# Asking for the x rows ahead of the w1 rows in a gathered two-stage product

**Profiler page.** One profiled execution on the slowest core, in us unless ns is written; L12 is line 12 of the kernel. 1 busy time (PEld: TensorE's weight loads), 2 busy tenths in 40 slices (PEclk: granted clock), 3 DMA queues, 4 the chain that ended last, 5 costly groups with the idle time before them and its releaser, 6 DMA issues. The chain is left out here.

```text
span 92.2 us, 1846 instructions
## 1 busy us (share of the span) xinstructions
PE 74.9 (81%) x395; PEld 61.0 (66%) x396; DVE 41.0 (44%) x115; ACT 33.8 (37%) x62; POOL 60.9 (66%) x63
## 2 busy tenths in 40 slices
PE   0099749999998999999999999999999999093000
PEld 0043147888886888888888888888888887092000
DVE  2691378455495207990430739835933323000000
ACT  6100426058722225935043178269350431211000
POOL 7537787877877877787778778778778764315200
PEclk9999995699999999999999999999999999999655
DMA  1105997889899954370613426071432245030000
GB/s 42 44 0 149 331 304 225 263 278 382 208 377 407 404 222 139 105 222 20 231 36 121 146 89 199 7 227 50 192 84 73 62 172 210 36 121 21 15 0 0
DMA packets 5506, 14.32 MB, mean 155 GB/s; under 512 B 1361, under 2 KB 1905, under 8 KB 5489
## 3 DMA queue, kind: packets, MB, share of 16 engines
q0 software_dynamic: 3472, 8.69, 28.3%
q1 hardware_dynamic: 2016, 5.44, 17.3%
HBM read 10.45 MB, written 4.72 MB: 165 GB/s over the span
## 5 line engine op out<-in xcount | busy, mean ns | idle before, releaser
L717 PE MATMUL z_ps<-w_hi,u_hi 128*128 (+1 forms) x68 | 28.6, 420 | 0.4 <-DVE u_lo L577 0.4
L717 PE MATMUL z_ps<-w_hi,u_lo 128*128 (+1 forms) x68 | 27.0, 398 | 0.0
L717 PE MATMUL z_ps<-w_lo,u_hi 128*128 (+1 forms) x68 | 27.0, 397 | 0.0
L299 POOL DMA_INDIRECT w_rows<-w,w_index x18 | 19.7, 1092 | 7.9 <-issue 4.0
L290 POOL DMA_INDIRECT x_tile<-x,x_index x18 | 19.1, 1060 | 5.5 <-issue 5.2
L306 POOL DMA_INDIRECT out<-z_tile,x_index x17 | 17.4, 1021 | 8.0 <-issue 4.3
L690 PEld LDWEIGHTS u_ps<-block,x_tile 128*128 128x128 f32 x140 | 18.8, 196 | 4.2 <-DMA x_tile<-x,x_index 2.9
L577 DVE TENSOR_TENSOR u_lo<-u_ps,u_hi 128x512 fp32r<-128x512 f32 x17 | 11.7, 690 | 21.1 <-ACT u_hi L384 17.8
L690 PE MATMUL u_ps<-block,x_tile 128*128 128x128 f32 x140 | 19.0, 279 | 1.9 <-DMA x_tile<-x,x_index 1.9
L391 ACT COPY z_tile<-z_ps 128x512 f32<-128x512 f32 x17 | 10.0, 585 | 27.1 <-PE z_ps L717 26.9
L717 PEld LDWEIGHTS z_ps<-w_hi,u_lo 128*128 128x128 f32 x68 | 13.1, 192 | 2.8
(11 more groups left out here) (63 smaller groups left out, 27.8 us busy)
## 6 DMA issues: line engine op xcount, KB each, us to landing
w_raw<-w SPq DMA_DIRECT2D x8, 512.0 KB, 6.4
w_raw<-w SPq DMA_DIRECT2D x4, 256.0 KB, 4.0
w_rows<-w,w_index POOLq DMA_INDIRECT x18, 2.9
x_tile<-x,x_index POOLq DMA_INDIRECT x18, 3.7
out<-z_tile,x_index POOLq DMA_INDIRECT x17, 3.0
head_sb<-head SPq DMA_DIRECT2D x1, 110.0 KB, 2.0
const_sb<-const SPq DMA_DIRECT2D x1, 82.0 KB, 2.0
out<-z_tile,half_index POOLq DMA_INDIRECT x2, 2.4
```

The lines of the kernel that those rows point to most:

```text
L299: nc.gpsimd.indirect_dma_start(w1_rows[:, t % GROUP, :], None, w1, bass.IndirectOffsetOnAxis(ap=w1_index[:, t:t + 1], axis=0), bounds_chec ...
L717: last = nc.tensor.matmul(z_ps[r % 2][:], u[:, r % 2, c * P:(c + 1) * P], w[:, 0, at] if first else w[:, bass.ds(place, 1), at], start=(c ...
```

**Old kernel.**

| | before |
|---|---|
| median of 3 runs | 94.95 us (94.08 to 96.47) |
| span of the profiled execution | 92.2 us |
| TensorE matmul busy | 74.9 us (81%) |
| VectorE busy | 41.0 us (44%) |
| ScalarE busy | 33.8 us (37%) |
| GpSimd busy | 60.9 us (66%) |
| x gathers | 18, 1060 ns each on GpSimd, 3.7 us from issue to landing |
| w1 gathers | 18, 1092 ns each on GpSimd, 2.9 us from issue to landing |
| stores | 17, 1021 ns each on GpSimd |
| DMA share, 6.0 to 12.9 / 12.9 to 20 / 20 to 40 / 40 to 60 us | 0.65 / 0.83 / 0.79 / 0.36 |
| granted clock, same stretches | 1.00 / 0.76 / 1.00 / 1.00 |

**Reference program.**

```python
def reference(x, itok_B_3_7, itok_B_0_15, L0_cond_weight, L1_cond_weights):
    # x (64, 32, 512), L0 weight (8, 512, 512), L1 weights (16, 32, 32), all float32
    x = x + einsum('bsi,boi->bso', x, L0_cond_weight[itok_B_3_7])
    x = x + einsum('bct,bcd->bdt', x, L1_cond_weights[itok_B_0_15])
    return x
```

**Patch.** In each tile's pair of gathers the x gather is now issued first and the w1 gather second. On TensorE the sums for the x index are made ahead of the wait for `cond_at` and of the sums for the w1 index, and VectorE writes `x_index` ahead of `w1_index`. The 17 empty lines at the top of the file are gone too, so line numbers after the change are lower by 17.

```diff
             def step(t):
+                gather_x(t + GROUP)
                 gather_w1(t + GROUP)
-                gather_x(t + GROUP)
                 if t >= 1:
                     scatter(t - 1)
...
             pool.wait_ge(index_ready, 1)
+            gather_x(0)
+            pool.wait_ge(index_ready, 2)
             gather_w1(0)
-            pool.wait_ge(index_ready, 2)
-            gather_x(0)
             for t in range(1, GROUP):
+                gather_x(t)
                 gather_w1(t)
-                gather_x(t)
...
+            dve.wait_ge(batch_ready, 1)
+            v.tensor_scalar(x_index[:], batch_ps[:], float(CH), const_of(C_XROW, 1), ALU.mult,
+                            ALU.add).then_inc(index_ready, 1)
             dve.wait_ge(cond_ready, 1)
             v.tensor_scalar(w1_index[:], cond_ps[:], float(CH), const_of(C_WROW, 1), ALU.mult,
-                            ALU.add).then_inc(index_ready, 1)
-            dve.wait_ge(batch_ready, 1)
-            v.tensor_scalar(x_index[:], batch_ps[:], float(CH), const_of(C_XROW, 1), ALU.mult,
                             ALU.add).then_inc(index_ready, 1)
...
+            in_rows(batch_ps, batch_at, batch_ready)
             pe.wait_ge(cond_at_ready, 1)
             in_rows(cond_ps, cond_at, cond_ready)
-            in_rows(batch_ps, batch_at, batch_ready)
```

**Predicted.** The prediction took TensorE to bound the kernel after its start. Tile 4's delay swallows any start gain: 94.95 + 1.3 = 96.25, less an allowance of 0.15 for shorter queue waits, gives 96.1 us, range 94.4 to 97.9.

**Effect.** Run time went up by 4.0%.

With the x rows asked first the kernel takes 98.41 us (median; 97.56 to 99.33), the kernel before 95.61 us in the same comparison (94.08 to 96.47). The ratio is 1.0395, 95% interval 1.0295 to 1.0495: slower by about 4%. The ratios here are taken only from the executions within about 1.5% of the fastest of the same kernel, so they are not the quotients of the medians (here 1.029). Either way the new order is slower: each of its four times lies above each of the kernel before. The prediction had forecast slower by 1.2% and a range that ended at 97.9 us.

A forecast was written before the change was run, and what follows sets the result against it.

The forecast's parts named there:

- At the start x rows come sooner, 0 to 0.7 us gained: Tile 0's start: x rows land about 1.3 us sooner, but w1 rows and block follow, so only 0 to 0.7 us gained.
- The chain at tile 4 moves the end by 1.3 us: Tile 4: w1 rows, block, weight splits, low part of u have no slack; w1 asked later moves them 1.3 us or slightly more.
- After it TensorE is dense, so the end moves by the same amount: Behind tile 4's chain TensorE runs without gaps, so the end moves by the same 1.3 us, 94.95 to 96.25 us.
- 1.3 us slot: GpSimd's queue: each w1 gather is asked one slot later, each x gather one earlier; a slot is 1.31 us.

**Why the prediction was wrong: right in direction, too small by more than half.**

The main cause of the measured 4% is in the last two tiles, and the prediction did not look there. Exchanging the order of the two gathers for tile 17 alone, out of 18 tiles, makes the kernel 4.25% slower (interval 2.65 to 5.85%; 97.73 against 95.3 us by the medians), much as the whole change does (3.95%, 2.95 to 4.95%; 98.41 against 95.61 us). With the x rows first for all tiles except the last four the kernel takes the time of before (ratio 1.0012, 0.9952 to 1.0073). With tile 17's w1 rows later, TensorE's queue reaches a branch of about 4 us with less time in hand, TensorE stands idle longer ahead of the last tile, and the last tile then runs at a lower clock.

**"At the start x rows come sooner, 0 to 0.7 us gained": wrong in sign.** TensorE's first tile started at 14.24 us instead of 12.90. The w1 rows of tile 0, now asked second at 7.85 us, were used at 13.58, and the block still had to be made behind them. With the order changed for tile 0 alone and the second adapter's load as before, TensorE still started at 14.46 us, so the second place of the w1 rows is the cause. But this start hardly counts, and the prediction's sum had taken no gain from it: with the new order on tiles 0 to 3 alone, start at 14.07 us, the ratio was 1.0042 (0.9978 to 1.0106).

**"The chain at tile 4 moves the end by 1.3 us": mechanism seen, mis-sized, and not what moved the end.** The w1 rows of tile 4 were asked 0.87 us later (18.60 against 17.73) and used 0.56 later (24.53 against 23.97). Tile 3's second stage began 0.55 us later, at 28.70. At tile 15 0.33 us of it was left (67.83 against 67.50). The same chain (w1 rows, block, weight splits, low part of u) came once more where the last adapter's weights are split: tile 15's w1 rows were used 1.52 us later (64.96 against 63.44), and TensorE's second stage of tile 14 began 0.87 us later (69.18 against 68.31). The prediction did not count it. By itself it seems to cost little: with tile 17's gathers moved ahead of one store, TensorE waited 0.93 us at that place, and the kernel took 94.91 us against 95.3 before.

**"After it TensorE is dense, so the end moves by the same amount": the step that failed.** TensorE's matmuls were nearly dense, but the kernel also has a chain that this density hides. From about 15 us on GpSimd does not rest: its gathers and stores follow each other at 0.3 us distance up to tile 17, with one gap of 0.55. This is the chain, in numbers of the kernel before and after (the low part of u is what VectorE computes for stage 2 of the same tile):

| link | before | after |
|---|---|---|
| GpSimd asks for tile 17's w1 rows | 69.29 | 70.76 |
| VectorE uses them, having waited | 71.61 (1.08) | 73.21 (1.25) |
| VectorE ends the low part of u of tile 16 | 74.24 | 76.30 |
| TensorE's queue begins the branch ahead of the last tile | 75.5 | 77.6 |
| the branch takes | 4.10 | 3.98 |
| the last tile's stage 2 starts | 80.64 | 82.66 |
| it runs, first to last matmul start | 2.85 | 4.34 |

The 1.3 us slot that each w1 gather lost was there as predicted, but here it is paid in full, since VectorE was already waiting for these rows before the change. Between the block and the low part of u VectorE then stands 1.42 us before and 1.89 after. In the five profiled variants that ask for tile 17's w1 rows first this time is 1.40 to 1.43 us; in the four that ask for its x rows first and make the block at the usual place it is 1.66 to 1.89. Why it grew is not settled. TensorE's program needs the block of tile 17 and the low part of u of tile 16 ahead of the branch, which asks whether there is another tile and goes to the code of the last one. A branch of 4 us is hidden only as far as the queue is ahead of the matmuls, and this lead is what the change takes away. All ten profiled executions, in us:

| x rows first for | branch begins | last matmul of tile 16 starts | lead | idle ahead of last tile | last tile runs | span |
|---|---|---|---|---|---|---|
| none (kernel before) | 75.5 | 78.15 | 2.7 | 2.10 | 2.85 | 92.2 |
| tile 0 alone | 76.7 | 79.03 | 2.3 | 2.03 | 2.86 | 93.0 |
| tiles 0 to 3 | 76.6 | 79.23 | 2.6 | 2.19 | 2.85 | 93.4 |
| all but 14 to 17 | 77.1 | 79.79 | 2.7 | 2.02 | 2.84 | 93.8 |
| all but 16 and 17 | 76.5 | 79.64 | 3.1 | 1.58 | 2.85 | 93.2 |
| all, 17's gathers ahead of one store | 77.0 | 80.21 | 3.2 | 1.28 | 2.84 | 93.4 |
| tiles 4 to 17 | 77.1 | 78.91 | 1.8 | 2.34 | 4.35 | 94.7 |
| all, blocks made one tile later | 77.6 | 79.55 | 2.0 | 2.67 | 4.34 | 95.7 |
| tile 17 alone | 77.9 | 79.63 | 1.7 | 2.57 | 4.12 | 95.6 |
| all (the change) | 77.6 | 79.28 | 1.7 | 2.99 | 4.34 | 95.7 |

The lead is 2.3 to 3.2 us in the six that run the last tile at the full clock and 1.7 to 2.0 us in the four that do not. The moment at which the w1 rows are asked does not decide by itself: with the new order on tiles 0 to 3 alone it was 70.40 us, and TensorE was later too, so that the lead stayed. When VectorE's blocks were made one tile later, all its waits for w1 rows past the start vanished and TensorE had almost no wait up to the end of tile 16, and the kernel still was 4.65% slower (3.70 to 5.60%): tile 17's block was ready only at 75.35 us, and the branch again began at 77.6. The page "Runtime: NRT & Kernel Launch" of the Trainium skill, section "Instruction fetch mechanics", says that a taken branch whose target is not in the current two pages of code forces a DMA fetch before execution goes on. The long branch here, 3.5 to 4.1 us where the two before it take 0.08, agrees with that, but no run took the branch away, so the fetch as its content is argued, not shown.

**The term that was missing altogether: the clock of the last tile, 1.49 us.** TensorE stood idle 2.99 us ahead of the last tile instead of 2.10, and in it the granted clock fell to the lower of its two levels (1.2 of 2.4 GHz); over the tile it was 0.64 instead of 1.00. In the ten profiled executions the clock fell in the last tile in the four with 2.34, 2.57, 2.67 and 2.99 us of idle time ahead of it, and in none of the six with 1.28 to 2.19 us. Its matmuls of 256 columns then started every 0.21 us instead of 0.12. The page "TensorE: Matmul & The Clock Gate" of the Trainium skill, section "Part 1: The HAM clock gate (the "warmup" mystery)", gives one matmul start per N / 1.2 GHz at the cold level. By that rule the estimate for 256 columns is 0.213 us, and the trace agrees.

The sum: 2.02 us of later start of the last tile and 1.49 us of lower clock are the 3.5 us between the profiled spans, 92.2 and 95.7 us. Of the 2.02 us, 1.13 is TensorE's matmuls being late when tile 16 ends (79.28 against 78.15) and 0.89 is the longer idle time behind it. The 1.49 us of the clock is the surer part: the last tile starts at 80.64 to 82.20 us in the six executions at full clock and at 81.63 to 82.66 in the four others, so the two groups overlap in the start and differ in the clock, and their spans (92.2 to 93.8, and 94.7 to 95.7) do not overlap. The profiled execution of the kernel before has the earliest start of all ten, so how much of the 2.02 us belongs to the change stays open. Open too is a share of tiles 14 and 15: with the x rows first except in tiles 16 and 17 the kernel was 2.0% slower (1.0 to 3.0%; 1.3% by the medians) at full clock in its last tile. And with tile 17's gathers moved ahead of one store, x rows still first, the ratio was 1.0124 (1.0022 to 1.0225), though its w1 rows were asked only 0.20 us earlier than after the change in the profiled execution; there most of the gain was the full clock.

**What to carry to other kernels.**

A dense matmul engine does not prove that it alone is the bound: follow the engine that hardly waits (here GpSimd's queue of gathers and stores) to the last thing that it releases, and ask what is one slot later there. Of two gathers for a tile, ask first for the one behind which another engine still has work and is seen waiting, even where its bytes are few. Read the last tile by itself: a long branch in the queue is hidden only by the queue's lead, and an idle stretch ahead of the last matmuls can cost a second time in the clock.

**What the runs showed of the hardware that was not expected.**

- The last branch of TensorE's queue took 3.5 to 4.1 us in each of the ten profiled executions, while the two earlier ones at the same line took 0.08 us.
- The granted clock of the last tile was 1.00 in an execution with 2.19 us of idle time ahead of it and 0.64 in one with 2.34 us. No run changed the idle time alone.
- In the first 30 us of the kernel before the small w1 gathers (16 KB) took 5.9 us from issue to landing in the median, nearly as long as the x gathers of 256 KB with 6.3 us; over the whole kernel it was 2.9 and 3.7 us.
